# A decoder block with attention and routed experts: batch loops written out, expert gathers moved by one unit, last cross query loaded in halves

### What is the reference?

```python
x = _layernorm(x + _L0_attn_ref(x, ...))                      # softmax(q k^T / scale) v, then Wo
x = _layernorm(x + _L0_xattn_ref(x, ctx_1024, ctx_1024, mask, ...))
# experts
probs = softmax(einsum('bsd,ed->bse', x, choice_w), axis=-1)
G, I = top_k(swapaxes(probs, -1, -2), k)                      # k = 256 tokens per batch and expert
x_in = take_along_axis(x[:, None], I[..., None], axis=2)
h = silu(einsum('bekd,edf->bekf', x_in, w1))
x_mlp = einsum('bekf,efd->bekd', h, w2)
out = zeros_like(x).at[b_idx, I].add(G[..., None] * x_mlp)
x = _layernorm(x + out)
```

### Which lines change?

On every engine the hardware loop over the batches 0 to 2 becomes a Python loop, so each batch has its own instructions, and all semaphore values are constants. GpSimd issues gather 3 ahead of the first unit, and gather n + 4 (before: n + 3) ahead of scatter n. In the last batch SyncE stores two pieces of the cross query, loads the first half of the heads, stores the other two pieces, and loads the second half; in the other batches its order is as before. `store_cross` and `load_cross` hold the statements that stood inline.

```diff
@@ SyncE, rest_of_batch
-                for i in range(9, 13):
-                    mc, half = (i - 9) // 2, (i - 9) % 2
-                    store_piece(b, i, [...], N)
-                stored(b, 10)
-                load_stack(qxs[:, :, :], qx_parts, 0, 0, s_qx[0])
+                def store_cross(pieces):
+                    for i in pieces:
+                        mc, half = (i - 9) // 2, (i - 9) % 2
+                        store_piece(b, i, [...], N)
+
+                def load_cross(mc):
+                    stored(b, 10 + 2 * mc)
+                    load_stack(heads_of(qst, 1) if mc else qxs[:, :, :], qx_parts, mc, 0, s_qx[mc])
+
                 if more:
+                    store_cross(range(9, 13))
+                    load_cross(0)
                     wait_apart(sp, s_ql[0], b * 96 + 96, s_ql[1], b * 96 + 96, s_kl[0], b * 96 + 96,
                                s_kl[1], b * 96 + 96)
                     store_front(b + 1, range(4))
-                stored(b, 12)
-                load_stack(heads_of(qst, 1), qx_parts, 1, 0, s_qx[1])
-                if more:
+                    load_cross(1)
                     stored(b + 1, 3)
                     load_stack(heads_of(qst, 0), q_parts, 0, 0, s_ql[0])
                     store_front(b + 1, range(4, 8))
+                else:
+                    store_cross(range(9, 11))
+                    load_cross(0)
+                    store_cross(range(11, 13))
+                    load_cross(1)
@@ SyncE, and in the same way GpSimd, ScalarE, VectorE and TensorE
-            with sp.Fori(0, B - 1) as b:
+            for b in range(B - 1):
                 rest_of_batch(b, True)
             rest_of_batch(B - 1, False)
@@ GpSimd, expert units
+            def gather_next(n):
+
+                if n == EARLY * E:
+                    pool.wait_ge(s_x2, B * 32 + START)
+                wait_apart(pool, s_tk, n // SLOTS * 2 + 1, s_gt, n - SLOTS + 1 + START)
+                gather(n)
+
+            gather_next(SLOTS)
             for n in range(UNITS):
                 e, b = unit(n)
-                if n + SLOTS < UNITS:
-
-                    if n + SLOTS == EARLY * E:
-                        pool.wait_ge(s_x2, B * 32 + START)
-                    wait_apart(pool, s_tk, (n + SLOTS) // SLOTS * 2 + 1, s_gt, n + 1 + START)
-                    gather(n + SLOTS)
+                if n + SLOTS + 1 < UNITS:
+                    gather_next(n + SLOTS + 1)
```

More of the change, by code:

```diff
@@ L498, in load_x @@
             def load_x(b):
-                if not isinstance(b, int):
+                if b:
                     wait_apart(sp, s_st, (b - 1) * ST_ALL + ST_SELF)
@@ L612, in rest_of_batch @@
                 wait_apart(sp, s_qx[0], b * 96, s_qx[1], b * 96, s_ql[1], b * 96 + 96)
-                for i in range(9, 13):
-                    mc, half = (i - 9) // 2, (i - 9) % 2
-                    store_piece(b, i, [qx_parts[k, mc * P:(mc + 1) * P, half * N:(half + 1) * N]
-                                       for k in range(3)], N)
-                stored(b, 10)
-                load_stack(qxs[:, :, :], qx_parts, 0, 0, s_qx[0])
+                def store_cross(pieces):
+                    for i in pieces:
+                        mc, half = (i - 9) // 2, (i - 9) % 2
+                        store_piece(b, i, [qx_parts[k, mc * P:(mc + 1) * P, half * N:(half + 1) * N]
+                                           for k in range(3)], N)
+                def load_cross(mc):
+                    stored(b, 10 + 2 * mc)
+                    load_stack(heads_of(qst, 1) if mc else qxs[:, :, :], qx_parts, mc, 0, s_qx[mc])
                 if more:
+                    store_cross(range(9, 13))
+                    load_cross(0)
                     wait_apart(sp, s_ql[0], b * 96 + 96, s_ql[1], b * 96 + 96, s_kl[0], b * 96 + 96,
@@ L743, in split @@
                             wait_apart(pool, s_p4, b * PIECES + i - 1)
-                        elif not (isinstance(b, int) and b == 0):
+                        elif b:
                             wait_apart(pool, s_p4, b * PIECES)
@@ L838, in _ @@
             split_max(0, 0, 0, SM_SELF // NG)
-            with pool.Fori(0, B - 1) as b:
+            for b in range(B - 1):
                 batch(b, True)
@@ L992, in _ @@
             attention(0, 0, 0, ST_SELF, ORDER_SELF, BANKS_SELF, SCALE_SELF, 9)
-            with act.Fori(0, B - 1) as b:
+            for b in range(B - 1):
                 rest_of_batch(b, True)
@@ L1386, in _ @@
             assert chain["steps"] == FIRST_STEPS
-            with dve.Fori(0, B - 1) as b:
+            for b in range(B - 1):
                 rest_of_batch(b, True)
@@ L1533, in maximum @@
                         pe.wait_ge(s_kl[g * G // 8], b * 96 + 96)
-                if n0 + n >= 2 or not isinstance(b, int):
+                if n0 + n >= 2 or b:
                     pe.wait_ge(s_smu, b * SM_ALL + n0 + n - 1)
@@ L1699, in close_stage @@
             def close_stage(b, cross):
-                if not cross and not (isinstance(b, int) and b == 0):
+                if not cross and b:
                     pe.wait_ge(s_cr, b * TURNS)
@@ L1851, in _ @@
             self_attention(at, 0, ORDER_SELF)
-            with pe.Fori(0, B - 1) as b:
+            for b in range(B - 1):
                 rest_of_batch(b, True)
```

### What did one profiled run look like?

The page is one execution under the profiler, slowest core; times in us unless marked ns, Lnnn a source line. Parts: engine busy times, 40 slices in busy tenths (PEclk is TensorE's granted clock), DMA queues, the critical chain, the costliest instruction groups (busy, mean ns, idle before and its releaser), DMA issues.

```text
span 1922.4 us, 31643 instructions
## 1 busy us (share of the span) xinstructions
PE 1650.6 (86%) x10280; PEld 821.1 (43%) x10280; DVE 1202.1 (63%) x2124; ACT 888.1 (46%) x1582; POOL 428.8 (22%) x543
## 2 busy tenths in 40 slices
PE   7499989797999797979997979899985879898974
PEld 3023325444333254443332554433333547777763
DVE  5577736756777567567775675677767534653433
ACT  2077783341777633427776334277752431111112
POOL 4300004302000043020000530200003202555553
PEclk9599999897999998979998989799997997999987
DMA  5700002723000027230000272200003014454484
GB/s 178 175 5 1 2 19 73 189 48 95 1 2 2 28 74 180 53 89 1 2 1 28 83 180 53 81 2 2 2 1 99 20 45 117 98 103 106 97 221 120
DMA packets 108290, 128.61 MB, mean 67 GB/s; under 512 B 17245, under 2 KB 81757, under 8 KB 108125
## 3 DMA queue, kind: packets, MB, share of 16 engines
q1 hardware_dynamic: 95836, 109.71, 20.9%
q0 software_dynamic: 12288, 16.79, 5.2%
HBM read 84.49 MB, written 40.79 MB: 65 GB/s over the span
## 4 chain that ended last, share of the span: by engine, by line
PE 58%; issue 13%; DVE 10%; DMA 5%; ACT 4%; POOL 4%; SPq 2%; DVEq 0%; ACTq 0%; POOLq 0%
PE banks L1640 12%; PE banks L1606 11%; PE banks L1550 10%; PE banks L1878 3%; PE banks L1891 3%; DMA kst<-x_rows,tok_g 2%; PE banks L1517 2%; PE banks L1541 2%; POOL acc_rows L805 2%; PE banks L1730 2%; PE banks L1590 2%; ACT nmT L948 1%; PE banks L1544 1%; PE banks L1788 1%; PE banks L1610 1%
## 5 line engine op out<-in xcount | busy, mean ns | idle before, releaser
L940 ACT ACTIVATE pT<-banks 128x512 f32<-128x512 f32 x1184 | 645.2, 595 | 275.4 <-PE banks L1606 168.9
L1102 DVE TENSOR_REDUCE nmf<-banks 128x1 f32<-128x1024 f32 x512 | 606.5, 1221 | 183.4 <-PE banks L1550 181.6
L1606 PE MATMUL banks<-qst,kst 99*128 99x512 bf16 x1024 | 351.9, 391 | 17.4 <-DMA qst<-nmT 7.0
L1550 PE MATMUL banks<-kst,qst 96*128 96x512 bf16 x1024 | 327.6, 404 | 34.5 <-DMA kst<-k_parts 23.0
L1640 PE MATMUL banks<-pT,V 128*32 128x512 f32 x2048 | 276.4, 611 | 17.3 <-ACT oT L928 12.3
L1606 PEld LDWEIGHTS banks<-qst,kst 99*128 99x128 bf16 x1024 | 96.2, 98 | 314.2 <-ACT pT L940 188.5
L766 POOL CAST nmp<-nmf 128x16 bf16<-128x16 f32 x64 | 12.7, 199 | 843.7 <-DVE nmf L1102 528.4
L1550 PEld LDWEIGHTS banks<-kst,qst 96*128 96x128 bf16 x1024 | 98.8, 101 | 148.8 <-issue 38.1
L1009 ACT ACTIVATE kst<-banks 128x512 f32<-128x512 f32 x64 | 38.1, 598 | 242.5 <-PE banks L1878 242.5
L1097 DVE TENSOR_REDUCE nmf<-banks 128x4 f32<-128x616 f32 x128 | 99.8, 798 | 74.8 <-PE banks L1544 68.0
L948 ACT ACTIVATE nmT<-banks 6x1024 bf16<-6x1024 bf16 x64 | 64.8, 1013 | 141.7 <-PE banks L1590 139.7
(11 more groups left out here) (193 smaller groups left out, 2262.6 us busy)
## 6 DMA issues: line engine op xcount, KB each, us to landing
qst<-q_parts SPq DMA_DIRECT2D x48, 256.0 KB, 6.1
kst<-k_parts SPq DMA_DIRECT2D x48, 256.0 KB, 4.4
qst<-in_w SPq DMA_DIRECT2D x16, 512.0 KB, 6.5
qxs<-in_w SPq DMA_DIRECT2D x16, 512.0 KB, 4.9
q_parts<-kst SPq DMA_DIRECT2D x48, 128.0 KB, 2.4
qxs<-qx_parts SPq DMA_DIRECT2D x24, 256.0 KB, 5.0
qst<-qx_parts SPq DMA_DIRECT2D x24, 256.0 KB, 5.6
kst<-in_xT SPq DMA_DIRECT2D x4, 1024.0 KB, 5.1
```

The source lines that it names most:

```text
L940: act.activation(pT[:, n % RING_P, :], PS[:, banks[what, n], :], ACT.Exp, scale=scale).then_inc(s_ex, 1)
L1102: dve.tensor_reduce(nmf[:, m % 2, j, t:t + 1], scores.rearrange("p a n -> p (a n)"), AX.X, ALU.max, negate=True).then_inc(s_smu, 1)
L1550: ins = pe.matmul(pair[:, half, :], qst[0:KQ, h, t * P:(t + 1) * P], kst[0:KQ, h, half * N:(half + 1) * N], start=True, stop=True)
L1606: ins = pe.matmul(ps, kst[0:KM, head, kc * P:(kc + 1) * P], qst[0:KM, head, cols], start=True, stop=True)
```

### How fast was the old version?

| | |
|---|---|
| time, median of 3 | 1919.73 us (1914.57 to 1921.86) |
| the profiled execution's own time | 1924.2 us |
| its span | 1922.4 us |
| granted clock of TensorE, mean | 0.926 |
| busy: TensorE, VectorE, ScalarE, GpSimd | 86%, 63%, 46%, 22% |
| chain that ended last | TensorE 58%, issue 13%, VectorE 10%, DMA 5%, ACT 4%, POOL 4% |

### Faster or slower?

The edit saved 2.4% of the run time.

| | before | after |
|---|---|---|
| time, median of 4 | 1918.83 us | 1871.83 us (1865.85 to 1877.55) |
| ratio, with its 95% interval | | 0.9756 (0.972 to 0.9792) |
| the profiled execution's own time | 1924.2 us | 1871.64 us |
| its span | 1922.4 us | 1869.5 us |
| mean granted clock | 0.926 | 0.935 |

The change takes 47 us by the medians. The profiled execution of before was slower than every timed one (1910.96 to 1924.02 us), so the two spans lie 52.9 us apart, and a difference between stages of these two profiles can be too large by some us.

The account below looks back on a forecast made before the run. TensorE, busy 86% of the span, was taken to set the pace. 1919.7 less 12 (loops), 25 (gathers) and 4.6 (last cross query) gave 1878, named as 1880 us because some expert gain may end in the scatters; range 1866 to 1900 us.

Parts of the forecast that it names:

- Gathers: Expert units: gathers issued one unit earlier return 25 of the 30.5 us TensorE waits for gathered rows.
- Last cross query: Last batch: the first half's load starts near 1469.8 us, so the first cross scores come 4.6 us earlier.
- Loops: Batch loop's two jumps back: 4.9 us of TensorE stop and 1.3 us of slower transposes each, 12 us back.
- The sum: Whole kernel: 1919.7 - 12 - 25 - 4.6 = 1878 us, named as 1880 us.
- The way to a slower kernel: Instruction stops within passes or lower TensorE clock in expert units, costing over 50 us: about 1930 us; chance of slower 0.04.

### Why was the prediction right, and the step that missed?

The main cause is the experts. Before, GpSimd issued the gather of a unit behind the scatter of an earlier one, in one queue, and that scatter had to wait for the unit's second layer and its gate. From the start of a unit's second layer through gate, scatter (3.5 us to issue both halves), gather and landing (2.8 us) to the transposes that waited for it was 13.5 us (1728.90 to 1742.44 us in the profile before), and 4.4 us later the second layer of the unit two further on began (1746.80). So this ring took 17.9 us for two units, 8.9 each, around matmuls that take 7.83 us a unit, and TensorE stood 30.5 us, in 25 stops. With the gather issued one unit earlier, and nothing else changed, the kernel took 1891.67 us in place of 1918.34: 26.7 of the 47 us. TensorE's waits for gathered rows fell to 4.3 us, and the experts from 305.4 to 276.2 us. By an estimate from these rows, TensorE at its own pace comes to those transposes 11.4 us after the second layer began (3.5 us and one unit of 7.83 us), 2.1 us too early for a path of 13.5 us; one more unit leaves 19.2 us for it.

- **Gathers, forecast 25 us: right.** It measured 26.7 us. Also as said, a gather that waits for its tokens holds a scatter back by about 3 us (2.9 in the trace after), and only the last units, which add to one batch in turn, let a little go: 4.1 us of gather waits are left there, and the chain that ended last runs through the scatters and their landings from 1801.87 us on.
- **Last cross query, forecast 4.6 us: right.** With two of its four pieces stored and the first half of the heads loaded at once, and nothing else changed, the kernel gained 5.4 us (ratio 0.9959 to 0.9987). The load starts 4.8 us earlier after the first stores, 1.6 us behind their issue (forecast 1.8), and the stop before the first scores is 3.7 us in place of 9.0. The late second half costs nothing.
- **Loops, forecast 12 us: the size held, its ground did not.** With the batch loops of all five engines written out, and nothing else changed, the kernel gained 9.9 us by the medians and 12.3 by the ratio (0.9914 to 0.9958). The prediction said that TensorE's two stops of 6 us, which it measured right, come back in full: 4.9 us each, and 1.3 each from transposes that run at the low clock, and that nothing else changes inside a pass. The stops are TensorE's own, for with its loop alone written out both fell from about 6 to 1.0 us. But that kernel gained 4.6 us (ratio 0.9966 to 0.9996), not 12, and with TensorE's loop kept and the other four written out the kernel gained 4.0 us (0.9971 to 0.9995) with both stops still there. This is the step that missed: the two stops of TensorE were to give all 12 us, and alone they gave 4.6; the other engines' loops were to give nothing, and alone they gave 4.0. That the term came out near its size is partly luck.
- **Where the rest of a stop goes** is seen in part. Up to the last batch most of it came: with TensorE's loop alone written out, the last batch began (with its first transposes) at 1416.99 us, against 1430.47, 1428.30 and 1426.42 us in the three profiles of kernels with all loops kept. But its last batch then took 168.4 us in place of 165.3, as the same matmuls kept TensorE busy 125.8 us in place of 122.8, at a granted clock of 0.85 in place of 0.86. With all five loops written out the passes have the same lengths within 0.3 us, though the times differ by 5.4 us; that difference lies ahead of the passes (285.6 against 287.7 us) and in the last batch (166.2 against 168.4 us). And with TensorE's loop kept and the other four written out the last batch began at 1418.09 us, almost as early, with both stops still there, so the earlier start is not the stops' alone. These are single profiles, and the three passes of one and the same code took 1143.4 us in one and 1137.9 in another. How much of the 4.0 us of the other engines' loops is their jumps, and how much the clock, stays open; no run separated them.
- **The sum.** By the medians the three parts alone give 26.7, 9.9 and 5.4, together 42.0 us; the whole change gave 47.0. By the ratios it is 45.1. The parts add up within their intervals, and 1871.83 us lies in the range of 1866 to 1900 us, 8 us below the 1880 us that were named.
- **The way to a slower kernel** was that three times the code makes the engines stop for instructions within the passes, or that TensorE gets a lower clock in the experts. Neither came: the waits of TensorE after the change show no such stop within the passes (its instruction packets fell from 92 to 82), and the experts run at a granted clock of 0.98 (before 0.96), although TensorE is busy 257 of their 277 us.

The Trainium skill, "Runtime: NRT & Kernel Launch", section "Instruction fetch mechanics", says that a taken branch whose target is not in the window of instructions already fetched forces a DMA fetch before execution can go on. The traces agree: two jumps go with ten more instruction packets of TensorE (92 against 82) and with stops of 5.85 and 6.12 us, and both stops fell to 1.0 us when that loop alone was written out.

### What carries over to other kernels?

Where one engine issues both the loads of the next work and the stores of the last from one queue, look at what a load stands behind: moving it ahead of a store that waits for results was worth 26.7 us, at no cost in memory. Read a loop's way back off the idle time with no releaser at its first instruction and compare it with a pass that is entered without a jump; but its worth at the end can be less than the stop itself (here 4.6 us for 12), so time it engine by engine before more code is written out for it. Where one data set is stored and loaded back in halves, load each half as soon as its own pieces are stored, and check that the later half is still early enough; here this was worth 5.4 us.

### What did the runs show of the hardware?

- A jump back to the start of a body of some 4,300 TensorE instructions (2,150 matmuls and as many weight loads per pass) stopped TensorE for 5.6 to 6.2 us in every profile that had it, and for 1.0 to 1.3 us at the same place where it had none. It went with five more packets of 16 KB on its instruction queue for each jump.
- Behind that stop the 32 transposes took 5.0 to 5.5 us in place of 3.7, and in the profile before the granted clock had a mean of 0.76 there in place of 1.00. The stop and this together come to 12 us for two jumps, but the kernel with TensorE's loop alone written out gained 4.6 us (ratio 0.9966 to 0.9996).
- Stages with the same code on every engine differ between profiles: the stretch up to the first pass took 285.0, 287.1 and 288.5 us in the three kernels that keep all loops, with TensorE busy 236.9, 238.2 and 239.1 us of it.
- In the expert units before, GpSimd issued four indirect DMAs to a unit: 1.6 us for each adding scatter of 128 rows and 1.0 us for each gather, with 0.3 us between, 6.4 us in all. That is less than the 8.9 us that a unit took, and than the 7.83 us that it takes now; what set the pace was the order of the queue, in which a gather stood behind a scatter that waited for its result.
